# Q projection halves of 5 and 6 steps, and a longer distance from the scores to the scaling and the transposes of P, in an attention and feed-forward layer on eight cores

**Trace summary.** How to read it: one execution, slowest core, us unless ns; L and a number is a source line. 1 busy time by engine, 2 the same in 40 slices (tenths; PEclk the granted TensorE clock), 3 DMA queues, 4 the chain that set the end, 5 groups by cost and what they waited for, 6 DMA issues and landing times.

```text
span 2101.7 us, 29400 instructions; the slowest of 8 cores (2092.9 to 2101.7 us)
## 1 busy us (share of the span) xinstructions
PE 1878.8 (89%) x10896; PEld 953.4 (45%) x10896; DVE 872.6 (42%) x1727; ACT 742.9 (35%) x1014; POOL 52.7 (3%) x102
## 2 busy tenths in 40 slices
PE   3889988888888888888888799999999999999999
PEld 2555554444444444444444344444444444444444
DVE  3523326665666666666665733112222122211220
ACT  3644436766667676666675610000000000000000
POOL 0000000000000000000000000000000000000000
PEclk9899999999999999999999999999999999999999
DMA  9656341111121111111211186555555555555530
GB/s 241 209 156 173 87 81 21 31 31 21 21 41 21 31 31 21 31 31 21 40 22 21 21 159 146 109 113 109 113 114 120 123 123 123 122 111 111 111 97 20
DMA packets 30523, 174.95 MB, mean 83 GB/s; under 512 B 3504, under 2 KB 7600, under 8 KB 15792
## 3 DMA queue, kind: packets, MB, share of 16 engines
q0 software_dynamic: 14112, 102.80, 28.3%
q1 hardware_dynamic: 16272, 70.26, 9.4%
HBM read 259.06 MB, written 16.78 MB: 131 GB/s over the span
## 4 chain that ended last, share of the span: by engine, by line
PE 76%; issue 8%; ACT 6%; DVE 6%; DMA 2%; DVEq 0%; ACTq 0%; POOLq 0%; SPq 0%
PE psE L687 21%; PE psE L653 21%; PE psQ L545 14%; PE psV L648 6%; PE psS L616 4%; PE psT L630 4%; PE psV L545 3%; ACT pt L521 3%; PE psKV L583 2%; DVE sb L395 2%; DMA xblk<-x 2%; ACT pb L510 2%; DVE qat L378 1%; DVE pb L406 1%; ACT xnt L494 1%
## 5 line engine op out<-in xcount | busy, mean ns | idle before, releaser
L545 PE MATMUL psQ<-xnt,wqs 128*128 128x512 bf16 x1728 | 436.6, 390 | 88.3 <-DVE qat L378 87.8
L653 PE MATMUL psE<-xnt,wit 128*128 128x512 bf16 x2048 | 449.7, 379 | 1.3 <-DVE wit L421 1.3
L687 PE MATMUL psE<-qat,wot 128*128 128x512 bf16 x2048 | 447.1, 379 | 0.0
L510 ACT ACTIVATE pb<-sb,mx 128x2048 bf16<-128x2048 f32 (+7 forms) x256 | 323.1, 1262 | 113.7 <-DVE mx L395 64.9
L521 ACT COPY pt<-psT 128x1024 bf16<-128x1024 bf16 (+5 forms) x384 | 292.4, 795 | 195.3 <-PE psT L630 195.1
L395 DVE CUSTOM_DVE_ANT_0 sb<-psS,rel_s 128x1024 f32<-128x1024 f32 (+3 forms) x256 | 261.3, 1021 | 148.6 <-PE psS L616 143.9
L687 PEld LDWEIGHTS psE<-qat,wot 128*128 128x128 bf16 x2048 | 200.5, 98 | 241.5
L653 PEld LDWEIGHTS psE<-xnt,wit 128*128 128x128 bf16 x2048 | 199.6, 98 | 239.4 <-issue 1.4
L545 PEld LDWEIGHTS psQ<-xnt,wqs 128*128 128x128 bf16 x1728 | 160.5, 100 | 252.0 <-issue 120.3
L448 DVE SCALAR_TENSOR_TENSOR wit<-wit,sct 128x4096 bf16<-128x4096 bf16 x31 | 137.2, 4425 | 327.4 <-DMA wit<-wqi 327.4
L630 PE MATMUL psT<-ident_s,pb 128*128 128x128 bf16 x2304 | 179.2, 224 | 16.3 <-ACT pt L521 16.0
(11 more groups left out here) (44 smaller groups left out, 640.1 us busy)
## 6 DMA issues: line engine op xcount, KB each, us to landing
xblk<-x SPq DMA_DIRECT2D x16, 2048.0 KB, 9.3
wqs<-wq POOLq DMA_DIRECT2D x32, 1024.0 KB, 9.3
wit<-wqi POOLq DMA_DIRECT2D x32, 1024.0 KB, 11.5
wot<-wo POOLq DMA_DIRECT2D x32, 1024.0 KB, 17.4
xo<-xT SPq DMA_DIRECT2D x32, 512.0 KB, 17.1
out<-xo SPq DMA_DIRECT2D x32, 512.0 KB, 13.6
wkvb<-wkv POOLq DMA_DIRECT2D x1, 2048.0 KB, 31.4
sct<-scales SPq DMA_DIRECT2D x32, 64.0 KB, 16.2
```

The lines of the kernel that those rows point to most:

```text
L510: e.activation(p_slice(g, n), s_slice(g, 0, n), AF.Exp, bias=mx[:, g % 4 * 2 + k:g % 4 * 2 + k + 1], scale=-1.0, accum_out=sm[:, g % 4:g % ...
L545: ins = e.matmul(q_bank(i)[:], wqs[:, w0:w0 + 128], xnt[:, dt * 1024 + qc * 512:dt * 1024 + (qc + 1) * 512], start=(dt == 0), stop=(dt == 31))
L653: return e.matmul(e_bank(ob, half), wit[ob % 3][:, dt * 128:(dt + 1) * 128], xnt[:, dt * 1024 + half * 512:dt * 1024 + (half + 1) * 512], ...
L687: ins = e.matmul(e_bank(ob, half), wot[ob % 4][:, h * 128:(h + 1) * 128], qat[:, h * 1024 + half * 512:h * 1024 + (half + 1) * 512], start ...
```

**Old kernel.**

| what | value |
|---|---|
| time, median of 3 runs | 2105.23 us (2103.13 to 2105.4) |
| span of the profiled execution, slowest core | 2101.7 us |
| spans of the 8 cores | 2092.9 to 2101.7 us |
| TensorE busy | 1878.8 us (89%) |
| VectorE busy | 872.6 us (42%) |
| ScalarE busy | 742.9 us (35%) |
| scores, first to last | 303.9 to 1211.1 us |

**Reference program.**

```python
xn = layernorm(x)                                  # x: 4 x 2048 x 4096
q = (xn @ Wq).reshape(B, S, 32, 128)               # 32 heads of queries
k, v = split(xn @ Wkv)                             # one head of keys and values
scores = q k^T / sqrt(128) + slope[h] * (pos_k - pos_q), causal
attn = softmax(scores) @ v
W = (w_q - 128) * scales                           # 4096 x 4096, scales by blocks of 32
out = x + attn @ Wo + xn @ W^T
```

**Modification.** The Q projection's share of a step is set so that its halves end at step ends: 11 steps hold two halves, the first over 5 steps, the second over 6. They are done after 220 steps instead of 240, and the feed-forward matmuls begin at step 224 instead of 244. VectorE does the reciprocal and the scaling of item g-2 in step g (before: g-1), TensorE the transposes of item g-4 (before: g-3); the products with V move one step with them. The number of buffers is as before.

```diff
-LAG = 3
+LAG = 4
+NORM = 2
...
-QSTEPS = 240
+PAIR = 11
+QSTEPS = (len(QG) - NQ1) // 2 * PAIR
...
 def q_upto(g):
 
-    return min((len(QG) - NQ1) * 32, (g + 1) * (len(QG) - NQ1) * 32 // QSTEPS)
+    if g < 0:
+        return 0
+    p, r = g // PAIR, g % PAIR + 1
+    return min((len(QG) - NQ1) * 32, 64 * p + (r * 32 // 5 if r <= 5 else 32 + (r - 5) * 32 // 6))
...
                 if g < NI:
                     row_min(g, 0)
-                if 1 <= g <= NI:
-                    row_reciprocal(g - 1)
+                if NORM <= g < NI + NORM:
+                    row_reciprocal(g - NORM)
                 if g < NI and len(chunks_of(ITEMS[g][1])) == 2:
                     row_min(g, 1)
-                if 1 <= g <= NI:
-                    normalise(g - 1)
+                if NORM <= g < NI + NORM:
+                    normalise(g - NORM)
```

**Effect.** Faster: a run takes 7.7% less time than it did.

| what | before | after |
|---|---|---|
| time, median of 4 runs each | 2104.18 us | 1941.57 us (1941.27 to 1942.02) |
| ratio, 95% interval | | 0.9228 (0.9214 to 0.9242) |
| span of the profiled core | 2101.7 us | 1939.7 us |
| mean granted TensorE clock of that core | 0.972 | 0.994 |
| TensorE busy; span less busy | 1878.8; 222.9 us | 1823.3; 116.4 us |

The kernel became 7.7% faster, 163 us, about twice the forecast of 74. The scores begin 2 us later and end 162 us earlier, and what follows the last scores takes 891 us in both, so all of it lies in the attention steps.

What follows compares the result with a forecast made beforehand. The prediction took TensorE, with interruptions, to set the pace between about 304 and 1224 us. Its terms, -75 - 10 - 25 + 15 + 20 = -75 us, gave 2030 us, range 1992 to 2072.

Steps and rivals of the forecast that it cites:

- the waits at psQ and before the product with V: Attention steps: 75 of 88 us before the Q projection gone, 25 of 41.0 us before the product with V.
- 10 more from the slow matmuls: Q projection: matmuls behind a psQ wait, 416 ns each against a mean of 390, speed up; 10 us gained.
- the longer tail without Q: End of the attention steps: Q ends at step 220, not 240, so the stretch without Q grows; 15 us lost.
- returning waits: Attention steps: remaining waits between the three engines take back an estimated 20 us.
- The rival: Waits reappear before scores and transposes, tail at half clock: 100 us or more added, about 2120 us; slower 0.05.

Runs made afterwards that it cites:

- both distances: Against the kernel before: scaling at 2 steps and transposes at 4, Q halves still ending inside steps over 240 steps; 2004.70 and 2005.16 us.

**Why the prediction was right in kind and less than half the size.**

The forecast was 2030 us, 74 us less than before; the kernel took 1941.57 us, 163 us less (ratio 0.9228, 0.9214 to 0.9242).

**The main cause.** In the attention steps TensorE sets the pace, and it stood waiting for VectorE's copy out of the one bank psQ (88.3 us) and for ScalarE's copies ahead of the product with V (41.0 us). Both waits go (to 13.8 and 2.4 us), and with both gone the granted clock of these steps is 1.00 instead of 0.95, which takes another 45 us off the matmuls of the four groups of these steps (Q projection, scores, transposes of P, products with V). Each part was put to the test by itself. Halves at step ends alone: 2031.39 us; the psQ wait goes, the V wait grows to 53.8 us. Transposes at four steps alone: 2059.80 us; the V wait goes, the psQ wait stays at 88.1 us. Both of these: 1965.67 us, 138 us gained where the two by themselves give 73 and 44, mainly because only without either wait does the clock stay up: the matmul time fell by 27 us with the halves alone, rose by 4 with the transposes alone, and fell by 42 with both. The scaling at two steps adds the last 24 us.

**Right: that the waits at psQ and before the product with V would go.** The prediction took 75 and 25 us for them; the profile after shows 74.5 and 38.6. The V wait was taken too small; the prediction gives no reason for the 16 us that it left. Its mechanism, the copies behind a 256-wide instead of a 2048-wide exponential, is borne out by the kernel that only moves the transposes to four steps: the V wait is 0.9 us there.

**The step that failed: "10 more from the slow matmuls".** This is the largest miss: the term was 10 us, and the four groups lost 45 us. The prediction looked at one group of five slow matmuls, 2.08 us or 416 ns each, and compared that with the mean of 390 ns. But successive matmuls overlap in the trace, and the 390 ns are the length of one of them. Five matmuls of the same kind at full clock, 4 us earlier, took 1.24 us:

```profile
804.18 1.24 PE L545 MATMUL psQ<-xnt,wqs 128*128 128x512 bf16 x5
```

So the slow five cost 0.84 us more, two thirds, where the comparison saw 7%. The whole size could also be read beforehand: the slowest core's mean clock was 0.972 over 2101.7 us, and one less the clock times the span is 59 us lost to the lower clock; the change could reach for what of it lies in the attention steps (0.95 over 920 us, 46 us). The Trainium skill, "TensorE: Matmul & The Clock Gate", section Terms, gives the same sum: the penalty is about the time spent at the lower clock times one less the ratio of the two. The traces agree, 47 us by the clocks against 45 us by the matmul time.

**Wrong: the longer tail without Q, +15 us.** The prediction said Q ends at step 220; that fits 40 halves, and there are 44. With 22 pairs of 11 steps it ends at step 242, two steps later than before, so there was no longer tail to pay for. From the last matmuls of Q to the first of the output projection, first in the kernel before, then in the kernel after:

```profile
1158.24 1.46 PE L545 MATMUL psQ<-xnt,wqs 128*128 128x512 bf16 x6
...
1226.73 0.59 PE L687 MATMUL psE<-qat,wot 128*128 128x512 bf16 x2
```

```profile
1006.77 1.46 PE L550 MATMUL psQ<-xnt,wqs 128*128 128x512 bf16 x6
...
1064.79 1.46 PE L692 MATMUL psE<-qat,wot 128*128 128x512 bf16 x6
```

The tail went from 67.0 to 56.6 us: 10 us shorter, where the prediction had it 55 us longer.

**Too large: 20 us of returning waits; and no term for the later scaling.** The prediction let the remaining waits between the engines take back 20 us. The transposes wait 11 us more, the scores 5 us less; 6 us came back. Of the scaling at two steps the prediction said nothing. With all of the change but that, the kernel took 1965.67 us, 24 us more, and 14 us of these two waits had come back. With it, VectorE's wait of 110.2 us for the exponential, ahead of the reciprocal, is 0.8 us; 25.3 us of waiting for the exponential now stand before the row minimum. Put in alone, the scaling at two steps bought only 11 us (2092.86 us), since the transposes, still at three steps, then waited 92.7 us for it.

**The rival did not occur.** The way to a slower kernel, waits that reappear before scores and transposes and a tail at half clock, would have needed 100 us; scores and transposes together wait 32.7 us after against 26.4 before, and the clock rose.

The terms together: 35 us more from the clock, 13 more from the waits, 15 from the longer tail that did not exist, 12 from returns that stayed away (2 us more of waiting in the first stage taken off). That is 75 of the 87 us by which the span's saving of 162 exceeded the forecast's 75. The other 12 lie mostly in busy time: TensorE's fell by 55.5 us, and the four groups, which overlap, account for 45 of them; what the rest is stays open.

**What to carry to other kernels.**

When the pacing engine waits often and for about 2 us at a time, price the wait together with the clock behind it: one less the mean granted clock, times the stretch, is time that can come back with the waits, all of it only when no long wait is left. With a single accumulation bank, let a group of matmuls end where other work of the engine follows, so that the copy out of the bank hides behind it: that alone took the wait from 88.3 to 21.1 us here. The Trainium skill, "Perfetto Trace Analysis", section Matmuls, asks for independent groups that rotate through different banks for the same end; no run here tried that. And lengthen a software pipeline at all its stages together: the scaling moved alone gained 11 us, moved on top of the transposes 55.

**What the runs showed that was not expected.**

As much idle time need not cost the same clock. With the scaling alone at two steps TensorE's idle time before the Q projection, the products with V, the transposes and the scores was 163.1 us, against 155.7 before, yet its clock was 0.986 against 0.972 and its matmul time 29 us lower. Its 84 waits before the transposes were at most 1.7 us long and its psQ waits at most 3.1; the psQ waits of before were up to 4.2 us. What went with the lower clock was the number of long waits. Counted in the traces of the profiled cores, over the attention steps (2 us is only where the count was started):

| kernel | TensorE's waits of 2 us and more | time at the lower clock, us |
|---|---|---|
| before | 28 | 99.0 |
| scaling at 2 | 13 | 37.5 |
| transposes at 4 | 29 | 105.8 |
| halves | 13 | 47.8 |
| both distances | 13 | 41.0 |
| halves, transposes at 4 | 2 | 10.2 |
| after | 1 | 3.4 |

With the halves alone, nine of the 13 stretches at the lower clock begin within 0.6 us of the end of a V wait of 2.1 to 2.3 us. With the transposes at four alone those V waits are gone, but psQ waits of up to 4.4 us are left, and the clock did not rise (0.968). That is why each of the two waits had to go before the clock came back whole. How long a wait must be was not tried, and a few stretches follow only shorter waits.
